# Where the softmax shifts are turned: from TensorE transposes to VectorE block transposes in a cross-attention kernel

## What was changed

TensorE's transposes, the identity matrix, its load and its buffer are removed. VectorE waits for the shifts itself, transposes `shifts` (128 x 64) in blocks of 32x32 into a new buffer `turned`, waits for that, and copies each quadrant of 32 partitions into rows 96 to 127 of the stack, repeated for the 4 heads: four copies of 32 x 256 elements from SBUF in place of one of 32 x 1024 from PSUM. GpSimd, which overwrites the shifts, now waits for these copies.

```diff
@@ -231,12 +232,12 @@
         mask = sb("mask", [P, B, QB, IP])
         any_box = sb("any_box", [P, QB, B])
         grid_sb = sb("grid_sb", [P, QB, 2])
-        ident_sb = sb("ident_sb", [P, P])
         ip_scores, ip_shifted = sb("ip_scores", [P, 2, HC, IP]), sb("ip_shifted", [P, 2, HC, IP])
         neg_max, sums, logs, shift = (sb(name, [P, 2, 2, HC]) for name in ("neg_max", "sums", "logs", "shift"))
-        shifts = sb("shifts", [P, 2, DH], F32R)
+        shifts = sb("shifts", [P, QB, DH], F32R)
+        turned = sb("turned", [P, QB, DH])
         X_NEXT, C_NEXT = B % 2, (B + 1) % 2
...
@@ -280,7 +281,6 @@
         scores = psum("scores", [P, HC, S])
         scoresT = psum("scoresT", [P, HC, S])
         pv = psum("pv", [P, 512])
-        shiftsT = scoresT[0:DH, 0, :]
         ip_acc = [pv, acc[:, 0, :], acc[:, 1, :], acc[:, 2, :], scores[:, 0, :]] + [
             t.rearrange("p h k -> p (h k)") for t in (scores[:, 2:4, :], scoresT[:, 0:2, :], scoresT[:, 2:4, :])] + [pv]
         OUT_BANKS = [g % RING for g in range(8)]
...
@@ -331,8 +331,7 @@
         logs_done = sem("logs_done")
         shifts_cleared, shift_step = sem("shifts_cleared"), sem("shift_step")
         mask_copied = sem("mask_copied")
-        shiftsT_done = sem("shiftsT_done")
-        shifts_in = sem("shifts_in")
+        shifts_in, turned_done = sem("shifts_in"), sem("turned_done")
         key_rows_loaded, key_rows_in = sem("key_rows_loaded"), sem("key_rows_in")
         scoresT_done, probsT_done = sem("scoresT_done"), sem("probsT_done")
         pv_done, pv_out = sem("pv_done"), sem("pv_out")
...
@@ -521,7 +520,7 @@
                             columns = shifts[:, r, 0:SHIFTS].rearrange("p (k j h) -> p k j h", k=2, j=2)
                             if u % 2 == 0 and started(chunk_number(ub, u // 2)):
-                                pool.wait_ge(shiftsT_done, chunk_number(ub, u // 2))
+                                pool.wait_ge(shifts_in, CORNERS * chunk_number(ub, u // 2))
                             nc.gpsimd.tensor_tensor(columns[:, :, 0, :], neg_max[:, r, :, :], logs[:, r, :, :],
                                                     ALU.subtract).then_inc(shift_step, 1)
                             pool.wait_ge(shift_step, 3 * n + 2)
...
@@ -817,12 +815,7 @@
                         got = chunk_at(b, turn, s, SHIFTS_LAG, prev, cur)
                         if got:
                             cb, ct, c = got
-                            dve.wait_ge(shiftsT_done, chunk_number(cb, c) + 1)
-                            if started(QB * (chunk_number(cb, c) - STACKS + 1)):
-
-                                dve.wait_ge(scoresT_done, QB * (chunk_number(cb, c) - STACKS + 1))
-                            nc.vector.tensor_copy(stacked[ROWS:P, stack_slot(ct, c), :, 0, :],
-                                                  shiftsT.unsqueeze(1).to_broadcast([DH, HC, S])).then_inc(shifts_in, 1)
+                            turned_shifts(chunk_number(cb, c), stack_slot(ct, c), cb, c)
                         if unit:
                             dve.wait_ge(exp_ip_done, n + 1)
                             nc.vector.tensor_reduce(sums[:, r, 1, :], ip_shifted[:, r, :, :], AX.X, ALU.add) \
...
@@ -837,7 +830,7 @@
                             if first(b):
                                 dve.wait_ge(shifts_cleared, 1)
                             else:
-                                dve.wait_ge(shiftsT_done, CHUNKS * b)
+                                dve.wait_ge(shifts_in, CORNERS * CHUNKS * b)
                             nc.vector.tensor_tensor(shifts[:, :, SHIFTS:SHIFTS + IP], mask[:, b, :, :],
                                                     shifts[:, :, SHIFTS + IP:DH].bitcast(F32), ALU.add) \
                                 .then_inc(mask_copied, 1)
...
@@ -848,6 +841,21 @@
                         if not cur and s < 2 * DRAINED:
                             ob, odd, n = drained(s)
                             with_residual(ob, odd, (n,))
+
+                def turned_shifts(g, slot, cb, c):
+
+                    dve.wait_ge(shift_step, 3 * UNITS // CHUNKS * (g + 1))
+                    if c == 0:
+                        dve.wait_ge(mask_copied, cb + 1)
+                    if started(QB * (g - STACKS + 1)):
+                        dve.wait_ge(scoresT_done, QB * (g - STACKS + 1))
+                    rows = stacked[ROWS:P, slot, :, 0, :].rearrange("p h (t n i) -> p n h t i", t=QB, n=CORNERS)
+                    nc.vector.transpose(turned[:, :, :].rearrange("p t i -> p (t i)"),
+                                        shifts[:, :, :].rearrange("p t i -> p (t i)").bitcast(F32)).then_inc(turned_done, 1)
+                    dve.wait_ge(turned_done, g + 1)
+                    for n in range(CORNERS):
+                        nc.vector.tensor_copy(rows[:, n, :, :, :], turned[DH * n:DH * (n + 1), :, :].unsqueeze(1)
+                                              .to_broadcast([DH, HC, QB, DH])).then_inc(shifts_in, 1)
                 def with_residual(b, odd, groups):
...
@@ -979,22 +985,6 @@
                                                   probsT[:, t, h, :], start=(t == 0), stop=(t == QB - 1))
                     mm.then_inc(pv_done, 1)
-                def transposed_shifts(chunk):
-
-                    if not chunk:
-                        return
-                    cb, _, c = chunk
-                    g = chunk_number(cb, c)
-                    pe.wait_ge(shift_step, 3 * UNITS // CHUNKS * (g + 1))
-                    if c == 0:
-                        pe.wait_ge(mask_copied, cb + 1)
-                    if started(g):
-                        pe.wait_ge(probsT_done, QB * g)
-                    for t in range(QB):
-                        mm = nc.tensor.transpose(shiftsT[:, t * P:(t + 1) * P], shifts[:, t, :].bitcast(F32),
-                                                 ident_sb[:, :])
-                    mm.then_inc(shiftsT_done, 1)
-
                 def unit_scores(unit):
                     if not unit:
...
@@ -1015,7 +1005,7 @@
                     cb, ct, c = chunk
                     g, slot = chunk_number(cb, c), stack_slot(ct, c)
                     if t == 0:
-                        pe.wait_ge(shifts_in, g + 1)
+                        pe.wait_ge(shifts_in, CORNERS * (g + 1))
                         if first(cb) and c < STACKS:
                             pe.wait_ge(key_rows_in, STACKS)
                     if started(QB * g + t):
...
@@ -1054,7 +1044,6 @@
                             project_out(*drained(s))
                         if transposed:
                             transposed_scores(transposed, 1)
-                        transposed_shifts(chunk_at(b, turn, s, SHIFTS_LAG, prev, cur))
                         values(chunk_at(b, turn, s, VALUES_LAG, prev, cur))
                         for piece in after:
                             project(b, turn, *piece)
```

More of the change, by code:

```diff
@@ L44, in decoupled_cross_attention @@
 def decoupled_cross_attention(nc, x, boxes, w_q, w_k, w_v, w_k_ip, w_v_ip, w_out, b_out, x_cols, ctx_cols, ip_cols,
-                              grid, ident, key_rows, out):
+                              grid, key_rows, out):
     B, D = x.shape[0], w_q.shape[1]
@@ L64, in decoupled_cross_attention @@
     SHIFTS = 4 * HC
+    CORNERS = P // DH
     assert ROWS + DH == P and SHIFTS + 2 * IP == DH
@@ L567, in _ @@
                     name=nc.get_next_instruction_name(), act_func_set_id=EXP_AND_LN, engine=mybir.EngineType.Activation))
-                act.dma_start(ident_sb[:, :], ident).then_inc(const_in, 16)
                 act.dma_start(grid_sb[:, :, :], grid).then_inc(const_in, 16)
@@ L707, in masks @@
                 def masks(qb):
-                    dve.wait_ge(const_in, 32)
+                    dve.wait_ge(const_in, 16)
                     dve.wait_ge(box_in, 16)
@@ L940, in _ @@
                         mm.then_inc(ip_rows, 1)
-                pe.wait_ge(const_in, 32)
                 def project(b, turn, kind, number, at, end):
@@ L1140 @@
     given["grid"] = _grid(16, 2)
-    given["ident"] = _np.eye(128, dtype=_np.float32)
     given["key_rows"] = _key_rows(4, 32, 256, 8)
```

## What the kernel has to compute

```python
q = split_heads(x @ w_q, 20)                      # x: 32 x 256 x 640
k, v = split_heads(text @ w_k, 20), split_heads(text @ w_v, 20)          # text: 32 x 248 x 1024
out_text = softmax(q @ k.T / sqrt(32)) @ v
k_ip, v_ip = split_heads(ip @ w_k_ip, 20), split_heads(ip @ w_v_ip, 20)  # ip: 32 x 8 x 1024
out_ip = softmax(q @ k_ip.T / sqrt(32) + mask_ip) @ v_ip
out = (merge_heads(out_text) + merge_heads(out_ip)) @ w_out + b_out + x
```

## The kernel as it stood

| Quantity | Before |
|---|---|
| Median of 3 runs | 2048.81 us |
| Profiled execution, its time | 2048.86 us |
| Span of the profiled execution | 2047.0 us |
| TensorE matmul busy (share of the span) | 2024.9 us (99%), granted clock 1.000 |
| VectorE busy | 1160.8 us (57%) |
| ScalarE busy | 1212.9 us (59%) |
| GpSimd busy | 669.4 us (33%) |
| Chain that ended last: TensorE in all | 94% |
| Chain: TensorE transposes of the shifts (L994) | 2% |
| VectorE copy into the stack (L824) | 160 times, 194.8 us, mean 1217 ns |

### Its profile

The page is one execution under the profiler, slowest core; times in us unless marked ns, Lnnn a source line. Parts: engine busy times, 40 slices in busy tenths (PEclk is TensorE's granted clock), DMA queues, the critical chain, the costliest instruction groups (busy, mean ns, idle before and its releaser), DMA issues.

```text
span 2047.0 us, 45811 instructions
## 1 busy us (share of the span) xinstructions
PE 2024.9 (99%) x16888; PEld 1888.8 (92%) x16888; DVE 1160.8 (57%) x2625; ACT 1212.9 (59%) x4093; POOL 669.4 (33%) x1447
## 2 busy tenths in 40 slices
PE   8999999999999999999999999999999999999999
PEld 8899999999999999999999999999999998899999
DVE  8555655565555655556555565556555565533333
ACT  7566666666666666666666666666666666511110
POOL 0333333333333333333333333333333333333332
PEclk9999999999999999999999999999999999999999
DMA  8877677777777777777677777777777776666665
GB/s 318 149 111 108 114 120 118 125 125 120 120 117 125 125 119 119 118 125 125 120 119 118 125 121 118 118 108 107 119 119 119 125 124 124 172 234 231 225 215 188
DMA packets 165565, 283.90 MB, mean 139 GB/s; under 512 B 14032, under 2 KB 117840, under 8 KB 161264
## 3 DMA queue, kind: packets, MB, share of 16 engines
q1 hardware_dynamic: 164928, 280.88, 71.4%
q10 hardware_dynamic: 432, 0.33, 0.1%
HBM read 112.72 MB, written 42.60 MB: 76 GB/s over the span
## 4 chain that ended last, share of the span: by engine, by line
PE 94%; DMA 2%; DVE 2%; ACT 1%; issue 1%; SPq 0%; POOL 0%; ACTq 0%; DVEq 0%; POOLq 0%
PE acc L888 70%; PE pv L978 8%; PE scores L1009 7%; PE scoresT L1024 7%; PE scoresT L994 2%; DMA stacked<-qk 1%; DMA x_in<-in_x_dram 1%; ACT scores L640 0%; DMA spare<-in_L_xattn_w_k_dram 0%; DMA probsT<-in_L_xattn_w_k_ip_dram 0%; DMA probsT<-in_L_xattn_w_q_dram 0%; DVE neg_max L806 0%; DVE wv_lo L733 0%; POOL x_in L544 0%; SPq L363 0%
## 5 line engine op out<-in xcount | busy, mean ns | idle before, releaser
L640 ACT ACTIVATE scores<-scores,neg_max 128x248 f32<-128x248 f32 x1280 | 564.8, 442 | 299.0 <-DVE neg_max L806 296.3
L686 ACT ACTIVATE probsT<-scoresT 128x1024 f32<-128x1024 f32 x320 | 332.3, 1038 | 219.6 <-PE scoresT L1024 219.5
L519 POOL TENSOR_TENSOR shift<-neg_max,logs 128x8 f32<-128x8 f32 x320 | 65.0, 203 | 1091.7 <-ACT logs L653 970.5
L806 DVE TENSOR_REDUCE neg_max<-scores 128x4 f32<-128x992 f32 x320 | 377.7, 1180 | 0.0
L888 PE MATMUL acc<-cT_hi,wk_lo 128*128 128x248 f32 (+1 forms) x1304 | 360.8, 277 | 0.0
L888 PE MATMUL acc<-cT_hi,wk_hi 128*128 128x248 f32 x1280 | 357.7, 279 | 0.0
L888 PE MATMUL acc<-cT_lo,wk_hi 128*128 128x248 f32 x1280 | 353.5, 276 | 0.0
L888 PE MATMUL acc<-wv_hi,cT_hi 128*128 128x320 f32 x1024 | 323.7, 316 | 0.4 <-DVE wv_lo L733 0.4
L888 PE MATMUL acc<-wv_hi,cT_lo 128*128 128x320 f32 x1024 | 316.2, 309 | 0.0
L888 PE MATMUL acc<-wv_lo,cT_hi 128*128 128x320 f32 x1024 | 316.2, 309 | 0.0
L640 ACT ACTIVATION_READ_ACCUMULATOR scores<-scores,neg_max 128x1 f32 x1280 | 264.1, 206 | 0.0
(11 more groups left out here) (129 smaller groups left out, 4152.6 us busy)
## 6 DMA issues: line engine op xcount, KB each, us to landing
stacked<-qk SPq DMA_DIRECT2D x480, 256.0 KB, 6.4
ctx_in<-in_ctx_cols_dram SPq DMA_DIRECT2D x32, 1024.0 KB, 6.9
x_in<-in_x_cols_dram SPq DMA_DIRECT2D x32, 640.0 KB, 9.6
attn_dram<-attnT SPq DMA_DIRECT2D x160, 128.0 KB, 4.6
late<-attn_dram SPq DMA_DIRECT2D x30, 640.0 KB, 7.1
late<-in_x_dram SPq DMA_DIRECT2D x30, 640.0 KB, 5.1
out_dram<-x_in SPq DMA_DIRECT2D x16, 640.0 KB, 6.0
out_dram<-ctx_in SPq DMA_DIRECT2D x15, 640.0 KB, 6.2
```

Source lines behind the costliest of these rows:

```text
L519: nc.gpsimd.tensor_tensor(shift[:, r, :, :], neg_max[:, r, :, :], logs[:, r, :, :], ALU.subtract).then_inc(shift_step, 1)
L640: ins = nc.scalar.activation(scores[:, h, 0:TEXT], scores[:, h, 0:TEXT], ACT.Exp, bias=neg_max[:, r, 0, h:h + 1], accum_out=sums[:, r, 0, ...
L686: nc.scalar.activation(probsT[:, t, :, :], scoresT[:, :, :], ACT.Exp).then_inc(probsT_done, 1)
L806: nc.vector.tensor_reduce(neg_max[:, r, 0, :], scores[:, :, 0:TEXT], AX.X, ALU.max, negate=True).then_inc(max_done, 1)
```

## Timing with the edit

The kernel now needs 1.3% less time.

The changed kernel takes 2021.47 us (median of 4 runs, 2020.54 to 2022.69) against 2048.88 us: a ratio of 0.9867 with a 95% interval of 0.985 to 0.9884, or 27.4 us less. The range of the prediction holds it; the forecast gain of 34 us was 6 us too large.

What follows compares the result with a forecast made beforehand. The prediction took TensorE, busy for 99% of the span, to bound the kernel: 2048.8 us - 34 us for the transposes + 1 us for small waits = 2016 us, rounded; it predicted 2015 us, between 2009 and 2026.

Steps and rivals of the forecast that it cites:

- TensorE's saving per chunk: On TensorE between projections and value products: 0.31 us for transposes minus 0.10 us that stays, 0.21 us per chunk, 34 us.
- VectorE's work in the slack: On VectorE in each chunk: block transpose and four copies take 1.9 us, within 3.8 us before the second product needs them.
- 1 us for small waits: Allowance over the whole kernel for small new waits: 1 us added to the forecast time.
- The other side: VectorE's five instructions take 4.1 us, TensorE waits 0.5 us per chunk, kernel about 2097 us; slower by over 0.2%: 0.04.

## Looking back

### Why the prediction was right, and where it overstated the gain

**The main cause.** The change makes the kernel 27.4 us faster because TensorE, 99% busy, no longer spends 0.23 us per chunk on transposing the shifts. A sequence fell from 53.43 to 52.29 us. With two idle transposes per chunk put back on TensorE, and all of VectorE's new work left in, a sequence took 53.43 us again and the kernel 2051.27 us. Nothing that VectorE or ScalarE gained by no longer waiting for TensorE is worth anything that can be seen.

**TensorE's saving per chunk.** The prediction took the transposes' 0.31 us, subtracted 0.10 us that the change to the value products costs in any case, and got 0.21 us per chunk and 34 us in all. Measured: 0.23 us per chunk, 36.5 us over 32 sequences. This term was right, and the method too: the last chunk, which had no transposes ahead of its value products, told beforehand what would stay. Without that subtraction the forecast would have been 50 us.

**VectorE's work in the slack.** The prediction estimated 1.9 us for the block transpose and four copies, with 3.8 us until TensorE needs the result. They took 1.5 us in mid-run (237 ns and four of 286 to 293 ns), and TensorE did not wait for them in the 30 middle sequences. Right, on the safe side.

**The step that failed: 1 us for small waits.** They came to 36.5 - 27.4 = 9 us by the medians, and to 10.3 us in the profiled execution, in three places:

- *In the last chunks, 4.6 us.* The prediction assumed that VectorE's instructions take the same time everywhere. The new copies read SBUF, the old one read PSUM. Where GpSimd adds the bias in SBUF at the same time, the four copies take 3.69 us instead of 1.24; TensorE waits 2.9 us, and then its granted clock falls to the level of 1.2 GHz (0.50 from 1756 to 1758 us), which costs an estimated 1.7 us more. With most of GpSimd's bias additions left out, the copies took 1.24 us and the kernel 2015.93 us, 5.5 us less than with the change. With the turned block in PSUM, the copies were not held up and the kernel took 2019.75 us, 1.7 us less. The Trainium skill, in "SBUF — State Buffer", section "Who interferes with whom", says that a VectorE copy in its two-port mode, and a VectorE operation with two inputs in SBUF, contend with GpSimd for a shared pair of ports, and that the one that starts second waits. The trace agrees: 3.69 against 1.24 us for the copies, 3.78 against 1.48 us for the subtraction, and nothing for the copies from PSUM. Which mode the copies ran in no run here shows.
- *In the loop, 4.4 us, of which the delays that follow are 3.4.* The prediction treated everything outside VectorE's path as slack. The stack of chunk 0 has none: it is issued 4 us behind 1.6 MB of inputs for the next sequence and takes about 9.5 us to land in the sequences where TensorE waits for it, against a median of 6.1. With TensorE 0.23 us faster per chunk, some sequences now reach that stack before it has landed, by 0.25 to 0.55 us. With the x load moved behind the stack, these delays fell from 3.7 to 0.7 us, though that kernel lost more elsewhere (2036.41 us), since GpSimd then held up the shifts and VectorE's copies.
- *In the setup, 1.3 us.* The first scores start at 57.97 us instead of 56.64, and the delay is there from the first matmul, at 9.07 instead of 7.63 us. It follows ScalarE, which starts on the first weight block at 7.33 instead of 5.89 us because the block lands later. The two kernels that load the identity matrix start on it at 5.84 and 5.89 us. The five that don't issue the 256 KB of boxes together with the weight block rather than 0.48 us behind it, and start at 6.59 to 7.33 us. That the two transfers hinder each other fits all seven, but no run changed only that order, so this cause is argued and not shown.

Of the last 1 us of the loop's shortfall, 0.8 lies in the first sequence, which took 52.61 us instead of 52.96, a gain of 0.35 and not 1.14 us. After 2.27 us of idle time ahead of the first scores, TensorE's granted clock was 0.81 from 57 to 60 us in the changed kernel and 1.00 before. With most of the bias additions left out, a kernel whose clock stayed at 1.00 there, the first sequence took 52.21 us, so about 0.4 us go with the clock. Executions of the changed kernel spread over 2 us (2020.54 to 2022.69), and the profiled one is the slowest of them.

**The other side.** The strongest way to slower was that VectorE needs 4.1 us per chunk and TensorE waits each time. Only the last two chunks made TensorE wait for the stack (0.76 and 2.91 us), and in the last of them the five instructions took 4.0 us. Two kernels in which the loads for the next sequence were issued later show how near it is in the loop: GpSimd's work on these inputs, moved onto VectorE's copies or ahead of the shifts, cost them 13 and 15 us.

### What to carry to other kernels

Where one engine is busy all the time, price what you take off it by the distance between the starts of its neighbours, and look for a place in the same trace where the piece is already missing. When work moves to another engine, ask also which memory its new instructions read: a copy from SBUF can be held up by GpSimd where the copy from PSUM that it replaces was not. And after a saving on the bounding engine, look for transfers that landed just in time before; they take back part of it.

### What the runs showed of the hardware that was not expected

A 32x256 copy by VectorE takes 286 ns from SBUF and 422 ns from PSUM, so four small copies from SBUF (1.24 us with their gaps) cost no more than one of 32x1024 from PSUM (1.22 us).

A held-up copy cost more than TensorE's wait for it. TensorE stood idle for 2.91 us until 1753.74, and its granted clock was then 0.50 from 1756 to 1758 us; after an idle time of 1.14 us at the same place, with the turned block in PSUM, the clock stayed at 1.00. The length of one wait does not decide it alone. All seven kernels idle for 2.25 to 2.31 us ahead of the first scores, and the clock then fell in four of them (0.64 to 0.82 from 57 to 60 us) and stayed at 1.00 in three, the kernel before among them; with the turned block in PSUM it also fell after a wait of 2.00 us. The Trainium skill, "TensorE: Matmul & The Clock Gate", section "What's actually happening", says that the clock is halved when TensorE has been idle and comes back under load. The traces agree in that every fall here follows an idle time of 2 us or more; that idle times of 2.25 us also passed without one is what they add.
